# Diagonal LSTM over group-normalised images: three images' moments on ScalarE, another order of the two chains' first steps, and a shorter Newton step

## The diff under test

The moments of images 4, 9 and 12 are taken by ScalarE, in halves of an image, with one pass for the sum and one for the squared deviations; VectorE's list has the other thirteen. In the order of the steps the unit of chain 1 is now appended ahead of that of chain 0, so (0,0), (0,1), (1,0), (0,2) ... becomes (0,0), (1,0), (0,1), (1,1) ..., and at the end (0,126), (1,125), (1,126) becomes (1,125), (0,126), (1,126). The Newton step has three operations in place of four, TensorE waits for its result in place of the variance, and one small memset of GpSimd's is moved to the front.

```diff
+SCALAR_UNITS = 1
-WAIT = 0
-SCALAR_STATS = ()
+HALVES = 2
+SCALAR_STATS = (4, 9, 12)
...
     for t0 in range(LEAD, STEPS):
-        units.append((0, t0))
-        for _ in range(2 if t0 - t > CLOSE and t0 >= LEAD + WAIT else 1):
+        for _ in range(2 if t0 - t > CLOSE and t else 1):
             units.append((1, t))
             t += 1
+        units.append((0, t0))
...
                 dve.wait_ge(s_rstd, c + 1)
-                link(nc.vector.tensor_tensor(temp, power, power, ALU.mult))
+                link(nc.vector.scalar_tensor_tensor(temp, power, -0.5, power, ALU.mult, ALU.mult))
                 link(nc.vector.tensor_tensor(temp, temp, variance, ALU.mult))
-                link(nc.vector.tensor_scalar(temp, temp, -0.5, 1.5, ALU.mult, ALU.add))
-                link(nc.vector.tensor_tensor(scale, power, temp, ALU.mult))
+                nc.vector.scalar_tensor_tensor(scale, temp, 1.5, power, ALU.add, ALU.mult).then_inc(s_scale, 1)
+                dve.wait_ge(s_scale, c + 1)
...
             def stats_piece(n):
+                m, pass_, part = SCALAR_STATS[n // (2 * HALVES)], n // HALVES % 2, n % HALVES
+                j, size = m % STAGES, H * W // HALVES
+                here, junk = image_ap(m, part * size, size), x_lo[:, 1, part, 0:size]
+                if pass_ == 0:
+                    for piece in range(part * PIECES // HALVES, (part + 1) * PIECES // HALVES):
+                        act.wait_ge(s_stage[j][piece], 16 * (m // STAGES + 1))
+                if n >= HALVES:
+                    act.wait_ge(s_sums, summed[-HALVES])
+                if pass_ == 0:
+                    last = nc.scalar.activation(junk, here, ACT.Identity, accum_out=sums[:, 0, part:part + 1])
                 else:
+                    last = nc.scalar.activation(junk, here, ACT.Square, bias=minus_mean[:, 0:1],
                                                 accum_out=sums[:, 1, part:part + 1])
...
                 tanh_cell(u, c, t)
-                if u < LEAD:
-                    for n in range(early + late * u // LEAD, early + late * (u + 1) // LEAD):
+                if u < SCALAR_UNITS:
+                    for n in range(early + late * u // SCALAR_UNITS, early + late * (u + 1) // SCALAR_UNITS):
                         stats_piece(n)
...
+            nc.gpsimd.memset(half[:], -0.5)
             nc.gpsimd.memset(bias_split[:], 0.0)
-            nc.gpsimd.memset(half[:], -0.5)
...
-                pe.wait_ge(s_var, c + 1)
+                pe.wait_ge(s_scale, c + 1)
```

More of the change, by code:

```diff
@@ L170, in diagonal_lstm_program @@
         half = sb("half", [P, B], F32)
-        sums = sb("sums", [P, 2, PIECES], F32)
+        sums = sb("sums", [P, 2, HALVES], F32)
         minus_mean = sb("minus_mean", [P, 1], F32)
@@ L205, in diagonal_lstm_program @@
         s_rstd = sem("rstd_ready")
+        s_scale = sem("group_scale_ready")
         s_init = sem("state_zeroed")
@@ L564, in stats_piece @@
             def stats_piece(n):
[L566 to L574, removed]
+                m, pass_, part = SCALAR_STATS[n // (2 * HALVES)], n // HALVES % 2, n % HALVES
[8 more added lines that the diff above has]
+                    last = nc.scalar.activation(junk, here, ACT.Identity, accum_out=sums[:, 0, part:part + 1])
                 else:
-                    last = nc.scalar.activation(junk, quarter, ACT.Square, bias=minus_mean[:, 0:1],
+                    last = nc.scalar.activation(junk, here, ACT.Square, bias=minus_mean[:, 0:1],
                                                 accum_out=sums[:, 1, part:part + 1])
-                if part + 1 < PIECES:
+                if part + 1 < HALVES:
                     summed.append(summed[-1] + 1)
@@ L582, in stats_piece @@
                 link(last)
-                if half == 0:
+                if pass_ == 0:
                     link(nc.scalar.activation(sums[:, 0, :], sums[:, 0, :], ACT.Identity, scale=-1.0 / (H * W),
@@ L590, in stats_piece @@
                                      accum_out=moments[:, m, 1:2]).then_inc(s_act_moments, 1)
-            summed = [0] * PIECES
+            summed = [0] * HALVES
             act.wait_ge(s_scales, 1)
@@ L601, in _ @@
                            banks[0][3][:].bitcast(F16)[:, 0:G * C]).then_inc(s_wready, 1)
-            early = 2 * PIECES * sum(m < B for m in SCALAR_STATS)
-            late = 2 * PIECES * len(SCALAR_STATS) - early
+            early = 2 * HALVES * sum(m < B for m in SCALAR_STATS)
+            late = 2 * HALVES * len(SCALAR_STATS) - early
             for n in range(early):
```

## What the kernel has to compute

```python
def _gn(v, G=32, eps=1e-5):
    v = v.reshape(B_, G, C_ // G, H_, W_)
    m, s = mean(v, axis=(2, 3, 4)), var(v, axis=(2, 3, 4))
    return (v - m) / sqrt(s + eps)

def step(carry, ist):                       # ist = w_is . skewed input + b_is
    h, c = carry
    gates = ist + w_ss[:, :, 0] . h_shift + w_ss[:, :, 1] . h + b_ss
    o, f, ig = split(sigmoid(gates[:, :3 * C])); g = tanh(gates[:, 3 * C:])
    c_new = f * c + ig * g
    h_new = o * tanh(c_new)

x = x + unskew(scan(step, skew(_gn(x))))    # 127 steps, row i skewed by i columns
```

## The kernel as it stood

| | |
|---|---|
| Median of three runs | 1181.02 us (1180.93 to 1181.36) |
| The profiled execution's own time | 1181.44 us |
| Its span in the profile | 1179.6 us |
| TensorE busy | 1050.3 us (89%) |
| VectorE busy | 1013.5 us (86%) |
| ScalarE busy | 669.5 us (57%) |
| GpSimd busy | 13.7 us (1%) |
| Granted TensorE clock, mean | 0.996 |

### One profiled run, no edit

The page is one execution under the profiler, slowest core; times in us unless marked ns, Lnnn a source line. Parts: engine busy times, 40 slices in busy tenths (PEclk is TensorE's granted clock), DMA queues, the critical chain, the costliest instruction groups (busy, mean ns, idle before and its releaser), DMA issues.

```text
span 1179.6 us, 23105 instructions
## 1 busy us (share of the span) xinstructions
PE 1050.3 (89%) x9468; PEld 734.7 (62%) x9468; DVE 1013.5 (86%) x2453; ACT 669.5 (57%) x1284; POOL 13.7 (1%) x13
## 2 busy tenths in 40 slices
PE   1003789999999999999999999999999999999996
PEld 0002788898776665555444444555566677899986
DVE  8898899999999988888787878787888888899886
ACT  2001555777666666556555555555666666777554
POOL 3000000000000000000000000000000000000000
PEclk9999999999999999999999999999999999999998
DMA  9991221222221131111111111112121212111110
GB/s 361 406 399 40 65 71 60 68 77 86 95 102 59 56 121 65 65 68 68 68 67 67 68 65 65 61 61 91 51 74 47 74 60 77 68 59 51 53 45 30
DMA packets 28473, 107.16 MB, mean 91 GB/s; under 512 B 4048, under 2 KB 6736, under 8 KB 27344
## 3 DMA queue, kind: packets, MB, share of 16 engines
q1 hardware_dynamic: 28368, 105.69, 24.5%
HBM read 70.06 MB, written 35.62 MB: 90 GB/s over the span
## 4 chain that ended last, share of the span: by engine, by line
PE 65%; DVE 24%; issue 6%; ACT 3%; DMA 1%; SPq 0%; POOLq 0%; POOL 0%; DVEq 0%
PE gate L708 29%; PE gate L694 22%; PE gate L714 7%; PE gate L712 7%; DVE fio L443 3%; DVE h_hi L458 3%; ACT cell_g L556 3%; DVE cell_g L445 3%; DVE stats L327 3%; DVE h_lo L465 3%; DVE h_out L463 2%; DVE x_lo L417 2%; DVE x_norm L412 2%; DVE x_raw L483 1%; DMA bias_in<-in_b_ss 1%
## 5 line engine op out<-in xcount | busy, mean ns | idle before, releaser
L708 PE MATMUL gate<-h_hi,w_t 128*128 128x24 f16 (+31 forms) x4032 | 549.1, 275 | 26.3 <-DVE h_hi L458 13.0
L547 ACT ACTIVATE fio<-gate,bias,down 128x208 f32<-128x208 f32 (+42 forms) x510 | 305.3, 632 | 228.8 <-PE gate L714 227.6
L708 PEld LDWEIGHTS gate<-h_hi,w_t 128*128 128x128 f16 x4032 | 320.2, 98 | 172.4 <-DVE h_hi L458 20.5
L694 PE MATMUL gate<-x_hi,w_t 128*128 128x16 f16 (+32 forms) x2032 | 357.4, 274 | 0.0
L694 PE MATMUL gate<-x_lo,w_t 128*128 128x16 f16 (+32 forms) x1016 | 267.3, 273 | 0.0
L712 PE MATMUL gate<-h_lo,w_t 128*128 128x24 f16 (+31 forms) x1008 | 243.2, 275 | 0.0
L714 PE MATMUL gate<-h_lo,w_t 128*128 128x24 f16 (+31 forms) x1008 | 243.1, 275 | 0.0
L443 DVE TENSOR_TENSOR fio<-fio,cell_g 128x32 f32<-128x32 f32 (+32 forms) x254 | 175.8, 692 | 65.7 <-ACT cell_g L547 60.6
L694 PEld LDWEIGHTS gate<-x_hi,w_t 128*128 128x128 f16 x2032 | 177.4, 98 | 66.9
L556 ACT ACTIVATE cell_g<-cell_g 128x16 f32<-128x16 f32 (+32 forms) x254 | 106.1, 418 | 152.2 <-DVE cell_g L445 149.7
L529 ACT CAST x_hi<-x_norm 128x192 f16<-128x192 f32 (+16 forms) x174 | 125.2, 720 | 91.1 <-DVE x_norm L403 49.5
(11 more groups left out here) (58 smaller groups left out, 333.9 us busy)
## 6 DMA issues: line engine op xcount, KB each, us to landing
stage<-in_x SPq DMA_DIRECT2D x48, 512.0 KB, 12.4
x_raw<-in_x SPq DMA_DIRECT2D x16, 512.0 KB, 15.0
x_raw<-in_x_diag SPq DMA_DIRECT2D x4, 1024.0 KB, 4.8
out_diag<-x_raw SPq DMA_DIRECT2D x4, 1024.0 KB, 4.2
x_raw<-in_x_diag SPq DMA_DIRECT2D x4, 960.0 KB, 4.6
out_diag<-x_raw SPq DMA_DIRECT2D x4, 960.0 KB, 3.7
x_raw<-in_x_diag SPq DMA_DIRECT2D x4, 896.0 KB, 4.4
out_diag<-x_raw SPq DMA_DIRECT2D x4, 896.0 KB, 3.6
```

The source lines that it names most:

```text
L547: last = nc.scalar.activation(out, banks[c][g][:, 0:n], func, bias=bias[:, g:g + 1], scale=down[:, 0:1])
L694: last = nc.tensor.matmul(out[g][:, 0:m], w_t[:, l, g, IS, :], moving, start=not small(t) and number == 0, stop=t == 0 and number == 2, sk ...
L708: nc.tensor.matmul(out[g], w_t[:, l, g, part, :], h_hi[:, c, a + shift:a + shift + n], start=False, stop=False, skip_group_check=True)
```

## Expected

VectorE's moments were taken to bound the start-up, and TensorE to be busy nearly throughout the steps between. Terms 10.9 + 0.2 + 0.7 - 0.5 = 11.3 us off 1181.0 gave about 1169.8 us, range 1166.5 to 1173.5.

## Timing with the edit

Faster: a run takes 0.8% less time than it did.

The changed kernel takes 1171.59 us (median of four runs, 1171.42 to 1171.92) against 1180.97 us for the kernel before: 9.4 us less, a ratio of 0.992 with a 95% interval of 0.9903 to 0.9938. The profiled execution took 1171.92 us, its span is 1169.9 us, 9.7 us shorter. That lies in the range that was forecast (1166.5 to 1173.5), 1.8 us above the likeliest value.

What follows compares the result with a forecast made beforehand.

Steps and rivals of the forecast that it cites:

- The moments: Start-up, VectorE: three images fewer end the moments at 91.4 us instead of 102.26 us, 10.9 us earlier.
- ScalarE's cost: Start-up: about 7.5 us per image in two passes on a nearly idle ScalarE; images 9 and 12 free in time.
- The order at the start: Chain 0's step 1 (1.5 us) moves behind chain 1's first step, costing roughly 1.4 us there; counted as nothing.
- The clumps: Block boundaries of the steps: both chains arrive side by side, VectorE's normalising comes in clumps; 0.5 us of loss allowed.
- The strongest way to the other side: Some 60 block starts: clumps make TensorE wait about 0.3 us each, 18 us, ending at 1187 us; chance of slower 0.05.
- The tail: End of the steps: chain 1's last two steps are separated, removing the 0.92 us wait for ScalarE, some 0.7 us gained.
- The Newton step: Start-up: the shorter Newton step was counted as 0.2 us gained.

## Review

### Why the prediction was right in direction and range, and 1.8 us too low

**Main cause of the outcome.** The kernel became 9.4 us faster because VectorE, which alone held back the second chain in the start-up, closed the last image's moments at 92.09 us instead of 102.26 us. With the moments alone moved and the old order of steps kept, the kernel took 1170.9 us; with the order and the Newton step alone it took 1181.3 us, the time of before. Of the 15.3 us of work that left VectorE, 10.2 us count, because the transfers of the images do not get shorter: with only half of the three images' data loaded the kernel took 1167.1 us.

**The moments: right idea, the term sized at 10.9 us, measured 10.17 us.** The forecast saw that VectorE alone was busy in the last 12 us and that the gain must stop where the transfers end. The step that failed is how they stop it, and it made this term 0.7 us too large. It put the end of the moments at the last transfer (89.8 us) plus two chunks and an aggregate, 91.4 us. In fact the transfers ended near 89 us, and VectorE read its last image without a wait, finishing 3 us behind them. The transfers bite earlier: VectorE waited 2.90 and 0.52 us for images 5 and 6 and 1.27 us for image 13, and then had three whole images of 5.1 us ahead of it. Together 4.7 us of waits, nearly all of the missing 5.1 us. An image of 2.1 MB lands in about 5.1 us at 409 GB/s (an estimate), just as fast as VectorE reads one, so once VectorE has caught up with the transfers it cannot get ahead of them again. Two runs show that this is the landing of images and not the choice of them: with image 13 in place of 12 on ScalarE the wait moved to image 14 (1.35 us) and the time stayed at 1171.65 us; with half of the three images' data not transferred, every engine having the same instructions, the moments ended at 87.78 us and the kernel took 1167.1 us.

**One image was moved for nothing.** With image 4 left on VectorE the kernel took 1171.4 us: on ScalarE its 5.1 us had only been turned into waits, mostly for images 5, 6 and 13.

**ScalarE's cost: harmless, as forecast, but larger than said.** The forecast put an image at 7.5 us and expected images 9 and 12 to be free before their buffers are wanted. An image takes ScalarE 8.7 us (58.91 to 67.62 us, image 9, four readings of 1.9 to 2.0 us with their small sums), against 5.1 us on VectorE. Two buffers did come late: SyncE, which issues the loads, waited 2.1 and 1.3 us for them. But the DMA engines had loads enough in hand and moved 388 to 411 GB/s in each stretch of 4 us from 22 to 86 us, and ScalarE finished image 12 at 82.3 us, 10 us ahead of the last moments.

**The order at the start: counted as nothing, cost 0.8 us.** The forecast set 1.5 us for chain 0's step 1, no longer ahead of the group statistics, against about the same (1.4 us) behind chain 1's first step. But in the old order this step hid the matmul of the group mean. With it out of the way the copy of the mean comes 0.76 us after the last moments, in place of 1.52 us, so only 0.76 us is saved; behind chain 1's first step the same step takes 1.56 us. Measured by how far each kernel is ahead of the kernel before at the same step, the old order with the moments on ScalarE led by 10.56 us after three steps and the new order by 9.55 us; 0.2 us of the difference was there already, in the end of the moments.

**The clumps: allowed 0.5 us, measured about 0.95 us.** Both chains now begin a block of steps side by side, and the forecast allowed 0.5 us for normalising that comes in clumps. With the new order the lead shrank from 9.6 to 8.6 us along the way, with the old order it stayed at 10.6 us, so this loss is the order's. In four other kernels with the new order it was 0.5 to 0.75 us. Little of it sits in the first 60 steps, which lost 0.2 us; most came between about 350 and 390 us and between about 950 and 1055 us. That the normalising shares coming side by side cause it was argued and not tested; it stays open. The strongest way to the other side, 18 us of such waits, did not come about.

**The tail: forecast 0.7 us, measured 1.05 us.** Chain 1's last two steps are no longer neighbours, and the wait of 0.92 us for ScalarE went away.

**The Newton step: forecast 0.2 us.** It is 0.2 us at each of the two starts (0.81 us from GpSimd's power to the first normalising before, 0.60 us after), of which the first counts for nothing, as it ends in the wait for image 13.

Sum by measurement: 10.2 for the moments, 0.2 for the second Newton step, less 0.8 and 0.95 for the order, and 1.05 at the tail, which is 9.7 us, the difference of the spans. Against the forecast of 11.3 us three terms came out worse, by 0.7, 0.8 and 0.45 us, and the tail better by 0.35 us: without that luck the miss would have been a little larger. (1181.0 less 11.3 is 1169.7; the forecast gave 1169.8.)

### What to carry to other kernels

When work is taken off an engine that works on data as it arrives, the engine soon overtakes the transfers: ask at every piece, not only at the last, whether it has landed, and move only as much as the transfers leave room for (here images 9 and 12 alone did as well as three). Letting a chain start one step earlier is worth nothing where the sum of all steps sets the end; the step that stood in front may have been hiding another engine's latency, and two dependent steps left together at the tail cost a wait once.

### What the runs showed of the hardware

**The clock of TensorE in the start-up.** The views show 0.50, the lower of the two levels (1.2 GHz), between about 27 and 109 us in the changed kernel, and 1.00 in the same stretch of the kernel before. That is no difference between the kernels. The trace of the kernel before holds no record of the clock ahead of 118 us, and the views count a stretch without a record as 1.00. The matmuls tell the level. Four of them, one with 41 columns and three with 40, in the kernel before where its row says 1.00, and in the same kernel five microseconds later, where the trace has a record of 1.00:

```profile
114.00:117.00 3.00, 2.81 (x80) 2.59 (x80) 2.58 (x17) 1.75 (x9) 0.00 (x0) 1.00 0.11 18
```

```profile
114.82 0.20 PE L691 MATMUL gate<-ones,bias_t 128*128 128x41 f16 x1
114.85 0.24 PE L694 MATMUL gate<-x_hi,w_t 128*128 128x40 f16 x2
114.92 0.20 PE L694 MATMUL gate<-x_lo,w_t 128*128 128x40 f16 x1
114.96 0.20 PE L691 MATMUL gate<-ones,bias_t 128*128 128x41 f16 x1
...
119.65 0.18 PE L691 MATMUL gate<-ones,bias_t 128*128 128x40 f16 x1
119.68 0.20 PE L694 MATMUL gate<-x_hi,w_t 128*128 128x40 f16 x2
119.73 0.18 PE L694 MATMUL gate<-x_lo,w_t 128*128 128x40 f16 x1
119.75 0.18 PE L691 MATMUL gate<-ones,bias_t 128*128 128x40 f16 x1
```

From the start of one group to the start of the next it is 0.14 us (114.82 to 114.96) and then 0.10 us (119.65 to 119.75). The changed kernel, where its row has 0.50, has the same 0.14 us:

```profile
106.87 0.20 PE L693 MATMUL gate<-ones,bias_t 128*128 128x41 f16 x1
106.90 0.24 PE L696 MATMUL gate<-x_hi,w_t 128*128 128x40 f16 x2
106.97 0.20 PE L696 MATMUL gate<-x_lo,w_t 128*128 128x40 f16 x1
107.01 0.20 PE L693 MATMUL gate<-ones,bias_t 128*128 128x41 f16 x1
```

So TensorE ran the first short steps at the lower level in both kernels. In each of the seven kernels profiled the first matmuls with 40 or 41 columns take about 34 ns, whether the row says 0.50 or 1.00. The mean granted clock of a whole run has the same gap in it: of 20 runs of the kernel before 13 had a mean near 0.996 and 7 near 0.955, with medians of 1181.08 and 1181.10 us.

In the changed kernel TensorE had stood idle since about 23 us when the clock fell at 27.0 us, and it rose at 108.9 us, after the steps' matmuls had begun at 98 us. The Trainium skill ("TensorE: Matmul & The Clock Gate", "What's actually happening") says that the idle state is the slow one and activity lifts it; the trace agrees.

The lower level costs little here. Up to 33 columns a matmul takes 27 to 28 ns at it. At the higher one 24 to 49 columns take 25 ns. Only those with 40 and 41 columns lose more, 9 ns each. The kernel before has 38 of them at the lower level and the changed one 53, which makes 0.3 and 0.5 us (estimates). The same page of the Trainium skill, under "Wait — 56ns, not 53.3ns?", gives a floor of about 25 ns from one matmul's start to the next, however few the columns; the trace agrees, with 25 ns at the higher clock.

**The transfers.** The images arrived at 388 to 411 GB/s (409 over the 26 us from 62 us on) with one core at work. The Trainium skill's "HBM Reference", "Specifications (TRN2)", has about 425 GB/s for a core that streams alone, and about 358 GB/s as its share when both stream; this case is near the first.
